# Four-deep loads in a token stage, and an expert list of 57 tiles instead of 64

**Trace summary.** One profiled execution on the slowest core, in us unless ns is written; L12 is line 12 of the kernel. 1 busy time (PEld: TensorE's weight loads), 2 busy tenths in 40 slices (PEclk: granted clock), 3 DMA queues, 4 the chain that ended last, 5 costly groups with the idle time before them and its releaser, 6 DMA issues. The chain is left out here.

```text
span 1170.5 us, 26697 instructions
## 1 busy us (share of the span) xinstructions
PE 1051.0 (90%) x6878; PEld 758.2 (65%) x6879; DVE 696.1 (59%) x1500; ACT 434.2 (37%) x1791; POOL 313.8 (27%) x503
## 2 busy tenths in 40 slices
PE   4999999999999999999999499797479899999990
PEld 3566587888788877887787455554256565666660
DVE  3662178888888888878887335654424333335555
ACT  2232055655565556655665222222122222222220
POOL 1010011111111111111111022543236776555650
PEclk9999899999999999999999599988779999999996
DMA  9430153431121121212121134657725665336767
GB/s 215 135 84 2 38 166 120 136 121 51 55 58 56 49 57 55 58 49 57 49 64 32 64 98 149 124 105 127 132 74 86 112 110 116 118 128 220 248 211 278
DMA packets 56054, 123.08 MB, mean 105 GB/s; under 512 B 14015, under 2 KB 24015, under 8 KB 55154
## 3 DMA queue, kind: packets, MB, share of 16 engines
q1 hardware_dynamic: 40082, 82.98, 27.1%
q0 software_dynamic: 15216, 38.39, 12.6%
q10 hardware_dynamic: 720, 1.31, 0.3%
HBM read 88.05 MB, written 38.26 MB: 108 GB/s over the span
## 5 line engine op out<-in xcount | busy, mean ns | idle before, releaser
L617 ACT ACTIVATE a_all<-s_all,m_neg 100x121 f32 (+1 forms) x624 | 237.4, 383 | 87.8 <-DVE m_neg L663 87.8
L517 PE MATMUL ps<-ctx_sb,shared 128*128 128x121 f32 x1248 | 168.2, 279 | 2.1 <-issue 2.1
L517 PEld LDWEIGHTS ps<-ctx_sb,shared 128*128 128x128 f32 x1248 | 153.0, 194 | 3.3 <-issue 3.1
L525 PE MATMUL ps<-shared,ctx_sb 128*121 128x512 f32 x312 | 143.1, 601 | 0.0
L563 PE MATMUL ps<-v,aT 121*100 x1248 | 127.0, 251 | 0.0
L652 DVE COPY aT<-ps 121x400 f32<-121x400 f32 x156 | 89.3, 572 | 63.5 <-PE ps L553 63.4
L1197 PE MATMUL ps<-w_sb,oT 128*128 x512 | 125.4, 389 | 0.8 <-ACT oT L1308 0.8
L563 PEld LDWEIGHTS ps<-v,aT 121*100 121x100 f32 x1248 | 126.0, 173 | 0.1
L1308 ACT ACTIVATE oT<-ps 128x512 f32<-128x512 f32 x64 | 38.2, 597 | 235.8 <-PE ps L1187 235.8
L1212 PE MATMUL ps<-w_sb,hT 128*128 x256 | 122.1, 600 | 1.1 <-DVE hT L1521 1.1
L617 ACT ACTIVATION_READ_ACCUMULATOR a_all<-s_all,m_neg (+1 forms) x624 | 117.0, 187 | 0.0
(11 more groups left out here) (201 smaller groups left out, 1348.1 us busy)
## 6 DMA issues: line engine op xcount, KB each, us to landing
ctx_sb<-ctx_tiles SPq DMA_DIRECT2D x78, 242.0 KB, 2.6
tokens_sb<-moe_dram SPq DMA_DIRECT2D x17, 512.0 KB, 4.9
w_sb<-w SPq DMA_DIRECT2D x16, 512.0 KB, 4.8
attn_dram<-o_norm POOLq DMA_DIRECT2D x39, 200.0 KB, 2.5
x_in<-x SPq DMA_DIRECT2D x8, 800.0 KB
tokens_sb<-attn_dram SPq DMA_DIRECT2D x25, 256.0 KB, 4.2
tokens_sb<-x SPq DMA_DIRECT2D x25, 256.0 KB, 4.5
norm_dram<-hn SPq DMA_DIRECT2D x25, 256.0 KB, 3.2
```

The costliest lines, as they stand in the source:

```text
L517: last = pe.matmul(ps[:, KPS, c * KW:(c + 1) * KW], wk_sb[:, k, c * P:(c + 1) * P], keys_in[:, k, :], start=(k == 0), stop=(k == DC - 1))
L525: last = pe.matmul(ps[0:KW, VPS, :], vals_in[:, k, :], wv_sb[:, k, :], start=(k == 0), stop=(k == DC - 1))
L617: last = act.activation(a_all[:, k, :], s_all[:, i % 2, k, :], ACT.Exp, bias=m_neg[:, k:k + 1], accum_out=l_tile[:, i % 2, k:k + 1])
```

**Starting point.**

| what | value |
|---|---|
| median of 3 runs | 1162.59 us (1156.17 to 1166.39) |
| the profiled execution's own time | 1172.42 us |
| its span | 1170.5 us |
| TensorE busy | 1051.0 us (90%) |
| VectorE busy | 696.1 us (59%) |
| GpSimd busy | 313.8 us (27%) |
| 660 to 670 us: TensorE busy | 0.00 us |
| 700 to 760 us: TensorE busy, granted clock | 53.91 us, 1.00 |
| 760 to 800 us: the same | 29.78 us, 0.85 |
| 900 to 1000 us: the same, GpSimd busy | 92.81 us, 1.00, 69.14 us |
| 1000 to 1100 us: the same, GpSimd busy | 98.85 us, 1.00, 59.18 us |

**Reference program.**

```python
x = x + xattn(layernorm(x), ctx, ctx, mask, Wq, bq, ..., Wo, bo, 16)   # heads of 32, D = 512
t = layernorm(x).reshape(-1, 512)
gates = softmax(t @ gate_w)                         # 8 experts
topk_g, topk_i = top_k(gates, 2)
tok_w = topk_g.sum(-1)
sel = (topk_i[:, :, None] == arange(8)).any(1)
h = gelu(einsum('nd,edh->enh', t, w1) + b1[:, None])   # 256 hidden
y = einsum('enh,ehd->end', h, w2) + b2[:, None]
x = x + einsum('end,ne,n->nd', y, sel, tok_w)
```

**Change tried.**

- Attention tiles and residual tiles each get four buffers in rotation instead of three used unevenly (0, 1, 2, 0, 1). The first four attention tiles are loaded near the end of the attention stage. SyncE issues attention loads, residual loads and stores in a new order.
- The token stage is written out tile by tile on every engine instead of looping over groups; the projection rotates over three PSUM banks; routing steps are spread over four tiles.
- The two bias tables of the experts (3 MB after broadcast) are loaded in eight slices during tiles 1 to 8, not in one piece each near the end of the stage.
- One region of slots per expert holds all groups. The list begins with the full tiles of the first three groups (23 entries), and goes on with all other tiles, in segments: 57 entries in all. The first ids are loaded by eight transfers of 15 tiles.
- The 20 slot scatters of the last two groups go three per two tiles, from tile 0; the second load of ids is issued at tile 15 and read at tile 16 (before: 24 and 27). One row block is combined per tile in the last 15 tiles (before: two per three tiles in the last 22).

```diff
-MTA = 2 * NA + E - 1
-MTB = 2 * RB + E - 1
-MT = MTA + MTB
+NB = 4
+NH = 3
+MTA = (2 * NA * P - E * (P - 1) - 1) // P + 1
+MT = 2 * NT + E - 1
+MTB = MT - MTA
+DONE = 2 * NA + E
...
+                sp.wait_ge(s_od, 16 * n2 + 16)
+                sp.sem_inc(s_held, 1)
+                for t in range(NB):
+                    sp.dma_start(a_in[:, t, :], attn_tiles[t]).then_inc(s_ai[t], 16)
...
-                with sp.Fori(1, NG) as g:
-                    for k in range(G):
-                        load(g, k)
-                        store(g - 1, G + k - 3)
-                sp.dma_start(b1_sb[:, :, :], b1.partition_broadcast(P)).then_inc(s_w["b1"], 16)
-                sp.dma_start(b2_sb[:, :, :], b2.partition_broadcast(P)).then_inc(s_w["b2"], 16)
-                for k in range(G - 3, G):
-                    store(NG - 1, k)
+                for t in range(NB):
+                    load_residual(t)
+                load_attention(NB)
+                load_attention(NB + 1)
+                load_residual(NB)
+                load_attention(NB + 2)
+                store(0)
+                load_residual(NB + 1)
+                for t in range(NT - 1):
+                    load_attention(t + NB + 3)
+                    store(t + 1)
+                    load_residual(t + NB + 2)
+                    if 1 <= t < 1 + E:
+                        e = t - 1
+                        sp.dma_start(b1_sb[:, e, :], b1[e].partition_broadcast(P)).then_inc(s_w["b1"], 16)
+                        sp.dma_start(b2_sb[:, e, :], b2[e].partition_broadcast(P)).then_inc(s_w["b2"], 16)
...
-                pool.dma_start(ids_in[0:E * RA, :], slots_dram[0:E * RA * P, :].rearrange("(t p) a -> t (p a)", p=P))\
-                    .then_inc(s_id, 16)
+                slot_tiles = slots_dram.rearrange("(e t p) a -> e t (p a)", e=E, p=P)
+                for e in range(E):
+                    pool.dma_start(ids_in[e * RA:(e + 1) * RA, 0, :], slot_tiles[e, 0:RA, :]).then_inc(s_id, 16)
...
-                    if 2 <= tile < 22:
-                        k = tile - 2
-                        scatter_slots(GA + k // (2 * G), k % (2 * G) // 2, k % 2, s_sb)
-                    if tile == 24:
+                    for k in range(tile * 3 // 2, (tile + 1) * 3 // 2):
+                        if k < 4 * G:
+                            scatter_slots(GA + k // (2 * G), k % (2 * G) // 2, k % 2, s_sb)
+                    if tile == 15:
...
-                with pe.Fori(1, NG - 1) as b:
-                    body(b)
-                body(NG - 1, ahead=G - 3)
+                for t in range(NT):
+                    transpose_attention(t + 3)
+                    project(t + 2)
+                    gate(t)
+                    transpose_norm(t + 1)
+                    if t > G and t % G == 1:
+                        prefixes(t // G - 1)
...
-                for tile in range(42, MT):
+                for tile in range(39, MT):
+                    t = tile - 42
                     if tile + 1 < MT:
                         bias(tile + 1)
-                    if tile % U < 2 or tile == MT - 1:
-                        t = tile // U * 2 + tile % U - 28
+                    if t >= 0:
                         combine(t, t % 2, t // 2 + 1, t // 2 if t > 1 else None, o_out[:, t % 2, :])
```

More of the change, by code:

```diff
@@ L26 @@
 RA = NA
[L27 to L32, removed]
-MTA = 2 * NA + E - 1
-MTB = 2 * RB + E - 1
-MT = MTA + MTB
+RT = NT
+SLOTS = E * RT * P
+CB = E * RA
+COLS = E * (RA + RT) + 1
+SEG = 3 * E
+NB = 4
[4 more added lines that the diff above has]
+DONE = 2 * NA + E
 U = 3
-MID = 33
+MID = 24
 DUMMY = 2 * N
@@ L98, in cross_attention_and_routed_ffn @@
         s_held = sem("held")
+        a_in = sb("a_in", [P, NB, D])
+        s_ai = [sem(f"attention_loaded_{j}") for j in range(NB)]
+        attn_tiles = attn_dram.rearrange("(t p) d -> t p d", p=P)
         ctx_sb = sb("ctx_sb", [P, 3, D])
@@ new lines, in store @@
+                def store(t):
+                    if t < NT:
+                        sp.wait_ge(s_hn, t + 1)
+                        sp.sem_inc(s_held, 1)
+                        sp.dma_start(norm_tiles[t], hn[:, t % NH, :]).then_inc(s_hs[t % NH], 16)
+                for t in range(NB):
[5 more added lines that the diff above has]
+                store(0)
@@ L1125, in gate, with transpose_attention @@
[L1125 to L1130, removed]
+                def transpose_attention(t):
+                    if t < NT:
+                        pe.wait_ge(s_ai[t % NB], 16 * (t // NB) + 16)
+                        pe.wait_ge(s_ot, t + 1)
+                        for c in range(DC):
+                            last = pe.transpose(ps[:, A_PS, c * P:(c + 1) * P], a_in[:, t % NB, c * P:(c + 1) * P],
+                                                ident[:, :])
+                        last.then_inc(s_ta, 1)
@@ new lines, in project, with gate @@
+                def project(t):
+                    if t < NT:
+                        pe.wait_ge(s_ot, t + 2)
+                        pe.wait_ge(s_x1, t)
+                        for c in range(DC):
+                            last = pe.matmul(ps[:, Y_PS[t % 3], :], oT[:, c, :], wo_sb[:, c, :],
+                                             start=(c == 0), stop=(c == DC - 1))
+                        last.then_inc(s_yp, 1)
+                def gate(t):
+                    pe.wait_ge(s_hT, t + 2)
+                    if t % G == 0:
+                        pe.wait_ge(s_lg, t // G + 1)
+                    for c in range(DC):
+                        last = pe.matmul(ps[:, L_PS, (t % G) * E:(t % G + 1) * E], hT[:, c, :], gate_sb[:, c, :],
@@ L1131, in gate, with transpose_norm @@
                                          start=(c == 0), stop=(c == DC - 1))
                     last.then_inc(s_gp, 1)
[L1134 to L1139, removed]
+                def transpose_norm(t):
+                    if t < NT:
+                        pe.wait_ge(s_hn, t + 1)
+                        pe.wait_ge(s_hT, t + 1)
+                        for c in range(DC):
+                            last = pe.transpose(ps[:, H_PS, c * P:(c + 1) * P], hn[:, t % NH, c * P:(c + 1) * P],
+                                                ident[:, :])
+                        last.then_inc(s_th, 1)
@@ L1147, in prefixes, with transpose_ids @@
                     pe.matmul(ps[:, F_PS, G * E:2 * G * E], ones[:, :], rows, start=True, stop=True).then_inc(s_pf, 1)
-                def transpose_ids(part, n):
+                def transpose_ids(part, n, rest):
                     pe.wait_ge(s_if, part + 1)
-                    pe.transpose(ps[:, I_PS, 0:n], ids_f[0:n, :], ident[0:n, 0:n]).then_inc(s_it, 1)
-                def body(b, routing=True, ahead=G):
-                    for j in range(G):
-                        if j + 3 < ahead + 3:
-                            transpose_attention(b, j + 3)
-                        if j + 2 < ahead + 3:
-                            project(b, j + 2)
-                        gate(b, j)
-                        if j + 1 < ahead + 3:
-                            transpose_norm(b, j + 1)
-                        if routing and j == 2:
-                            prefixes(b - 1)
+                    last = pe.transpose(ps[:, I_PS, 0:n], ids_f[0:n, 0, :], ident[0:n, 0:n])
+                    if rest:
+                        last = pe.transpose(ps[:, I_PS, n:n + rest], ids_f[0:rest, 1, :], ident[0:rest, 0:rest])
+                    last.then_inc(s_it, 1)
                 pe.sem_inc(s_ot, 1)
@@ L1241, in _ @@
                 prefixes(NG - 1)
-                with pe.Fori(1, 9) as m:
+                with pe.Fori(1, 5) as m:
                     for j in range(U):
                         step(U * m + j + 2, j, m)
-                transpose_ids(1, E * RB)
-                for tile in range(29, MTA - 2):
+                step(17, 0, 5)
+                transpose_ids(1, P, E * RT - P)
+                for tile in range(18, MTA):
+                    if tile == MTA - 1:
+                        pe.wait_ge(s_tl, 2)
                     step(tile, (tile - 2) % U, (tile - 2) // U)
-                pe.wait_ge(s_tl, 2)
-                with pe.Fori((MTA - 4) // U, (MT - 4) // U) as m:
+                with pe.Fori((MTA - 2) // U, (MT - 3) // U) as m:
                     for j in range(U):
                         step(U * m + j + 2, j, m)
-                step(MT - 2, (MT - 4) % U, (MT - 4) // U)
                 behind = expert(MT - 2)
@@ L1293, in _ @@
                 act.sem_inc(s_th, 2)
-                attention(0, 0)
-                attention(0, 1)
-                deviation(0, 0)
-                attention(0, 2)
-                normalised(0, 0)
-                deviation(0, 1)
-                body(0)
-                with act.Fori(1, NG - 1) as b:
-                    body(b)
-                body(NG - 1, ahead=G - 3)
+                act.wait_ge(s_warm3, 1)
```

(197 more changed lines are left out.)

212 lines of the change are left out of this document (83 added, 129 removed).

**After the run.** Change in run time: -4.4%.

The changed kernel takes 1109.1 us (median of 4 runs, 1106.44 to 1110.85), the kernel before 1159.38 us in the same comparison: ratio 0.9561, 95% interval 0.95 to 0.9621. That is 50.3 us less.

A forecast was written before the change was run, and what follows sets the result against it. TensorE was taken to set the pace, except GpSimd during slot scatters. Sum: 1162.6 - 20 - 4 - 12 + 3 - 28.8 + 6 + 5 + 3 = 1114.8, called 1113 us for half-clock savings; 8 in 10 between 1094 and 1134.

The forecast's parts named there:

- the early loads: Attention stage: attention loads issued early there save about 4 us at the start of the token stage.
- Late attention loads: Token stage: four buffers and loads issued three tiles ahead hide about 20 of 29 us of TensorE waits.
- half-clock time: Token stage: TensorE restarts at half clock after waits; shorter waits save this too, taking 1114.8 to 1113 us.
- The 28.9 us of waits: Token stage: TensorE waits 28.9 us for attention tiles, up to 11.5 us at once, because loads start late.
- Biases at the stage change: End of token stage: spreading the 3 MB of bias loads beside a 19.11 us store takes 12 us back.
- eight id loads: End of token stage: eight id loads on GpSimd where there was one cost 3 us.
- Seven tiles fewer: Expert stage, steady part: seven tiles fewer at 4.11 us of TensorE each save 28.8 us.
- Denser scatters: Expert stage: the same 20 slot scatters in 14 tiles are less hidden on GpSimd, about 6 us more.
- later ids: Expert stage: second id load one tile before its use instead of three, about 5 us of waiting.
- denser combining: Expert stage: combining 15 row blocks in 15 tiles instead of 22 loads the DMA engines more, 3 us.
- The fetch of fresh instructions: Token stage: fetches queue behind biases and tile loads, 7.5 us per tile, 59 us more, about 1172 us; slower 0.02.

The follow-up runs named there:

- second kernel: The kernel before with its 20 slot scatters of the last two groups issued three per two tiles from tile 0; 1162.05 us against 1158.8, ratio 1.0037.

**Why the prediction was right.**

The time was 1109.1 us where 1113 was forecast, with 1094 to 1134 around it. The sum was nearly met, but several of its terms were wrong in size and one in its carrier, and part of the closeness is luck: the expert stage gave more than forecast, and the early loads gave less. The main cause of the gain is twofold. TensorE no longer waits for late attention loads in the token stage (17.9 us come back with the old load schedule) and waits less at the stage change behind it (13.9 us less, most of it because GpSimd waits 12.9 us less for its last slot scatters). And the expert list is seven tiles shorter, at 4.1 us each.

- **Late attention loads, forecast 20 us plus some half-clock time: right.** The token stage from first transpose to last gate matmul fell from 162.6 to 139.4 us (160.3 in a second kernel whose token stage is that of before), with TensorE busy 100.00 of the 100 us from 680 to 780 (90.45 before). With the old load schedule put back alone, the changed kernel took 1127.0 us, 17.9 more, with 13.3 us of waits for loads and half-clock time behind one of them. The forecast ascribed the lateness to uneven buffers and to the residual's wait ahead of the load in SyncE's order. With three even buffers in the new order the kernel took 1108.22 us, with four even buffers in the old order 1109.5, so the residual's wait ahead of the load does no harm once there are four even buffers. What evenness alone or order alone is worth with three buffers was not measured. The loads did not become faster (median from issue to landing 3.6 us before, 4.5 after, longest 12.1 and 12.6); they are issued earlier. The Trainium skill, page "DMA: Bandwidth & Descriptors", section "Anatomy of one DMA — SWDGE (gpsimd) path", says that a DMA engine waits on no semaphore and every wait is spent on the sequencer that issues. The trace agrees: SyncE spent 87.8 us of the old token stage at the residual's wait, and the next attention load stood behind it in SyncE's order.
- **The 28.9 us of waits was misread, with little effect.** The forecast took 28.9 us of TensorE's waits for attention loads for waits inside the stage, and priced the early loads at 4 us beside it. In fact 11.5 of it was the one wait ahead of the first transpose, and 17.4 lay inside. The early loads cut the 11.5 to 9.6 us, and what is left is put down to TensorE's own queue at the change of blocks, not to a load: 1.9 us saved, not 4.
- **The clock: the mechanism right, the term small.** After a wait of 3.9 us for a load in the run with the old schedule, the granted clock was 0.53 over the next 6 us, and the projection took 5.75 instead of 3.44 us, 2.3 us more for this wait alone. The forecast gave 1.8 us for all of them. With the old schedule the token stage grew by 18.8 us, 5.5 more than its waits for loads; how much of that is clock is not shown. The Trainium skill, page "TensorE: Matmul & The Clock Gate", section "Part 1: The HAM clock gate (the "warmup" mystery)", names a half-rate state and a full one. The trace agrees: the granted clock of the kernel after was 1.00 from 680 to 780 us and 0.50 from 805 to 810, at the change of stages.
- **Biases at the stage change, forecast -12 + 3 us: the size was near, the carrier was another.** The gap from the last gate matmul to the first expert transpose fell from 21.9 us (19.0 in that second kernel) to 8.0. The forecast said that a store of 19.11 us, beside the biases, held the stage up. But GpSimd's load of ids waits only for stores of the first 15 tiles, the last of them issued at 759.6 us, and for slot scatters, the last of them issued at 826.7 us; it left at 845.0. Its wait was for the landing of the last slot scatters, 17.3 us before and 4.4 after. With the biases put back in one late piece alone that wait was 11.1 us and the gap 14.7. So the biases carry 6.7 us; the other 4.3 to 7.2 us come from the rest of the change, and which part of it stays open. The 3 us for eight id loads in place of one do not show: the chain from 798.4 to 806.26 us, where the ids are first used, runs through the last tile's normalising and VectorE's routing, not through them.
- **Seven tiles fewer, forecast -28.8 us: right.** Six empty tiles added to the end of the list cost 24.5 us in the trace, 4.1 each (26.4 us in the medians), and from tile 22 on the two kernels run at 4.149 and 4.146 us per tile.
- **Denser scatters, later ids and denser combining, forecast +6, +5 and +3 us: too much.** The first 22 tiles cost 6.4 us more in all. Dense scatters alone, put into the kernel before, cost 3.3 us (a second scatter in a tile adds 1.3 us of GpSimd's time). Some 3.5 us fall at tiles 15 to 17, where the second id load is issued and read one tile apart. Denser combining cost 1.9 us at most: the last 15 tiles took 4.18 us each, against 4.06 for the last 15 before, and 4.10 to 4.18 in five variants of the changed kernel. TensorE waited 2.6 us in all from 945 to 1083 us, although the DMA engines moved 298 GB/s at a busy share of 0.95 from 1060 to 1070 us. The step that failed is this one: a higher load on the DMA engines was priced though TensorE still set the pace.
- **The fetch of fresh instructions for written-out code, the strongest way to a slower end, did not occur.** TensorE was busy without a break from 680 to 780 us, and no wait in the token stage was longer than 1.0 us after the first transpose.

The expert stage thus gave 22.6 us where 14.8 were forecast (28.8 less 14), and the token stage with the stage change 33 to 39 us (by the two executions) where 33 were.

**What to carry to other kernels.**

When one engine issues loads and stores in order, count the lead of a load from the wait that stands ahead of it in that queue, not from its own buffer. Here four even buffers in the old order were enough, and so were three even ones in a better order. An average over a wait group must be cut to the stage before it is priced: 11.5 of 28.9 us lay outside. A bulk load that nobody needs yet belongs where the DMA engines have room and no small transfer on the critical path is in flight: 3 MB of biases cost 6.7 us at the stage change and nothing on TensorE's path when spread over eight tiles. Once TensorE sets a steady pace, a tile less is worth its full period, and more DMA beside it costs little until a wait shows (1.9 us at most here). The name that a profile gives to a wait should be held against the conditions in the code: here it named a store that the waiting engine did not need.

**What the runs showed of the hardware.**

- A slot scatter on GpSimd costs 0.98 us and 0.30 us between it and the next operation, so a second one in a tile adds 1.3 us.
- Slot scatters of 4 bytes per row landed later with bulk transfers in flight: GpSimd waited 4.4 us for the last of them, and 11.1 us with 3 MB of biases on the DMA engines.
- GpSimd's wait ahead of the id load has several conditions. The profile of the kernel before named a store (17.3 us), because the semaphore of a later store rose last, at 844.76 us; that of the slot scatters, which the load did need, had risen at 844.42.
- The kernel before spread from 1154.17 to 1166.39 us in the comparison, the one after from 1106.44 to 1110.85. The run with four buffers and the old order spread by 1.25 us.
